# Moving q's half of a scaling from GpSimd to DVE in a pipelined attention layer

**Profile.** One profiled execution on the slowest core, in us unless ns is written; L12 is line 12 of the kernel. 1 busy time (PEld: TensorE's weight loads), 2 busy tenths in 40 slices (PEclk: granted clock), 3 DMA queues, 4 the chain that ended last, 5 costly groups with the idle time before them and its releaser, 6 DMA issues.

```text
span 861.9 us, 14167 instructions
## 1 busy us (share of the span) xinstructions
PE 738.1 (86%) x5560; PEld 520.5 (60%) x5560; DVE 533.6 (62%) x1156; ACT 395.1 (46%) x526; POOL 377.2 (44%) x266
## 2 busy tenths in 40 slices
PE   0998588999997999996789999976776999998676
PEld 0676456777765667774356677763334667777443
DVE  5398888149697442313468888853344698887443
ACT  0646012464621255442456677642234676775221
POOL 2114520011441040202878899921434699995210
PEclk9999799999999999998799999999897899999899
DMA  9700000000000000000001111100000011110000
GB/s 279 227 1 0 1 1 0 1 1 2 1 1 1 1 0 1 2 1 0 13 13 27 31 34 36 30 2 0 7 6 7 20 26 39 27 39 14 1 20 30
DMA packets 18535, 20.30 MB, mean 24 GB/s; under 512 B 1907, under 2 KB 12838, under 8 KB 18470
## 3 DMA queue, kind: packets, MB, share of 16 engines
q1 hardware_dynamic: 18470, 19.39, 8.4%
HBM read 10.88 MB, written 1.05 MB: 14 GB/s over the span
## 4 chain that ended last, share of the span: by engine, by line
PE 68%; DVE 19%; ACT 6%; issue 4%; POOL 1%; DMA 1%; SPq 0%; DVEq 0%; ACTq 0%; POOLq 0%
PE ps L1284 10%; PE ps L1275 10%; PE ps L1168 9%; PE ps L1316 7%; PE ps L1356 3%; PE ps L1551 3%; PE ps L1404 3%; PE ps L1384 3%; PE ps L1540 2%; PE ps L1235 2%; PE ps L1322 2%; PE ps L1541 2%; DVE mx L1025 2%; DVE arena L841 2%; DVE W L1029 2%
## 5 line engine op out<-in xcount | busy, mean ns | idle before, releaser
L1284 PEld LDWEIGHTS ps<-W,arena 128*128 128x128 f32 x1024 | 135.9, 194 | 64.7 <-issue 59.2
L754 ACT ACTIVATE arena<-ps,colv 128x512 f32<-128x512 f32 x128 | 87.3, 687 | 184.9 <-PE ps L1275 184.7
L1284 PE MATMUL ps<-W,arena 128*128 128x128 f32 x1024 | 136.5, 277 | 3.3 <-DVE x L988 1.7
L1275 PE MATMUL ps<-arena,W 128*128 128x512 f32 x256 | 134.2, 608 | 0.7 <-ACT arena L754 0.7
L577 POOL TENSOR_SCALAR arena<-arena,colv 128x512 f32<-128x512 f32 x32 | 25.4, 794 | 208.8 <-PE ps L1275 201.9
L594 POOL TENSOR_TENSOR rn<-ssq,cst 128x16 f32<-128x16 f32 x32 | 93.8, 2931 | 14.0 <-DVE ssq L1019 11.6
L588 POOL TENSOR_TENSOR arena<-arena,tabs 128x512 f32<-128x512 f32 x64 | 90.3, 1431 | 16.3 <-ACT arena L693 16.3
L601 POOL TENSOR_TENSOR arena<-arena,rn 128x1024 f32<-128x1024 f32 x32 | 79.5, 2484 | 34.5 <-DVE arena L1010 30.5
L1001 DVE TENSOR_TENSOR arena<-arena,tabs 128x1024 f32<-128x1024 f32 x32 | 44.4, 1386 | 50.3 <-ACT arena L693 50.2
L1168 PE MATMUL ps<-cst,arena 128*128 128x128 f32 x352 | 51.6, 286 | 23.4 <-DVE arena L841 17.9
L1316 PE MATMUL ps<-wqkv,arena 128*128 128x512 f32 x128 | 65.7, 638 | 5.7 <-ACT arena L684 3.3
(11 more groups left out here) (168 smaller groups left out, 1368.3 us busy)
## 6 DMA issues: line engine op xcount, KB each, us to landing
arena<-arena SPq DMA_DIRECT2D x56, 130.0 KB, 2.3
W<-in_L_ffn_W SPq DMA_DIRECT2D x1, 2048.0 KB, 9.2
W<-in_L_ffn_W SPq DMA_DIRECT2D x8, 256.0 KB, 6.8
wqkv<-in_L_ffn_wqkv SPq DMA_DIRECT2D x1, 1536.0 KB
x<-in_x SPq DMA_DIRECT2D x2, 512.0 KB, 6.8
out<-x SPq DMA_DIRECT2D x4, 256.0 KB, 2.2
w<-in_L_ffn_w SPq DMA_DIRECT2D x1, 682.0 KB
rows<-in_rows SPq DMA_DIRECT2D x1, 516.0 KB
```

Source lines behind the costliest of these rows:

```text
L754: a.activation(ring[:, n % 2, f * N:(f + 1) * N], bank_h(i), ACT.Gelu, bias=b1c[:, n % E, f:f + 1]).then_inc(gelu_done, 1)
L1275: mm(bank_h(j), W1[:, n % E, f * P:(f + 1) * P], xe[:, n % 2], start=True, stop=True).then_inc(h0_done, 1)
L1284: last = mm(cols(bank_y(m), f), ring[:, m % 2, c * N + f * P:c * N + (f + 1) * P], W2[:, m % E, c, :], start=(c == 0), stop=(c == FC - 1))
```

**Timings so far.**

- median time: 865.21 us (862.17 to 867.02, 3 runs)
- the profiled execution: time, span: 863.91 us, 861.9 us
- PE busy: 738.1 us (86%)
- DVE busy: 533.6 us (62%)
- ACT busy: 395.1 us (46%)
- POOL busy: 377.2 us (44%)
- chain that ended last: PE 68%, DVE 19%, ACT 6%, issue 4%, POOL 1%

**Computes.**

```python
def _layer(x, wqkv, qs, ksc, wo, lg, lb, w1, b1, w2, b2):
    h = shift_token(x)
    q, k, v = jnp.split(h @ wqkv, 3, axis=-1)        # to 8 heads of 64 each
    q = l2norm(q) * qs                               # t / norm(t) over a head's 64
    k = l2norm(k) * ksc
    q, k = rotary_xpos(q, k)                         # q*cos*scale + rotate_half(q)*sin*scale, k with 1/scale
    o = local_attention(q, k, v)                     # windows of 64, softmax over the own and the one before
    x = x + o @ wo
    ...                                              # feed-forward part
```

**Change tried.** One operation of GpSimd on 128 x 1024 values becomes two of half the size, one on each engine. On DVE, q's half stands between the first rotation product of one tile and the maximum of another; k's half stays where the whole stood. The wait of the transposes is split in two.

```diff
-STEP_DVE = (("rotate", 1), ("rotate1", 0), ("less_max", 2), ("sums", 0), ("normalise", 3), ("updated", 4))
-STEP_POOL = (("inverse_norms", 1), ("scale", 1), ("rotate2", 0))
+STEP_DVE = (("rotate", 1), ("rotate1", 0), ("scale_q", 1), ("less_max", 2), ("sums", 0), ("normalise", 3), ("updated", 4))
+STEP_POOL = (("inverse_norms", 1), ("scale_k", 1), ("rotate2", 0))
...
-                def scale(b, l, t):
+                def scale_k(b, l, t):
                     k = tile_number(b, l, t)
                     pool.wait_ge(rot_sum, k + 1)
                     pool.wait_ge(rn_ready, k + 1)
-                    qk = front["t1"][:, b % 2].rearrange("p (g d) -> p g d", d=D1)
-                    g.tensor_tensor(qk, qk, bc(rn[:, b % 2], 2, D1), ALU.mult).then_inc(rotated, 1)
+                    keys = front["t1"][:, b % 2, 512:1024].rearrange("p (g d) -> p g d", d=D1)
+                    g.tensor_tensor(keys, keys, bc(rn[:, b % 2, H1:2 * H1], 2, D1), ALU.mult).then_inc(k_scaled, 1)
...
+                def scale_q(b, l, t):
+                    k = tile_number(b, l, t)
+                    dve.wait_ge(rot_sum, k + 1)
+                    dve.wait_ge(rn_ready, k + 1)
+                    q = front["t1"][:, b % 2, 0:512].rearrange("p (g d) -> p g d", d=D1)
+                    v.tensor_tensor(q, q, bc(rn[:, b % 2, 0:H1], 2, D1), ALU.mult).then_inc(q_scaled, 1)
...
                 def transpose_qk(b, l, t):
                     k = tile_number(b, l, t)
-                    pe.wait_ge(rotated, k + 1)
-                    for i, (bank, done, moved) in enumerate(((Q_BANK, q_transposed, q_moved), (K_BANK, k_transposed, k_moved))):
+                    for i, (bank, scaled, done, moved) in enumerate(((Q_BANK, q_scaled, q_transposed, q_moved), (K_BANK, k_scaled, k_transposed, k_moved))):
+                        pe.wait_ge(scaled, k + 1)
                         free(bank)
```

More of the change, by code:

```diff
@@ L406, in build @@
         ss_ready = sem("ss_ready"); rn_ready = sem("rn_ready"); rot2_ready = sem("rot2_ready")
-        rot_sum = sem("rot_sum"); rotated = sem("rotated"); v1_done = sem("v1_done"); v1_ready = sem("v1_ready")
+        rot_sum = sem("rot_sum"); q_scaled = sem("q_scaled"); k_scaled = sem("k_scaled"); v1_done = sem("v1_done"); v1_ready = sem("v1_ready")
         v_marked = sem("v_marked")
@@ L640, in _ @@
                         inverse_norms(i, *rest)
-                    if name == "scale":
-                        scale(i, *rest)
+                    if name == "scale_k":
+                        scale_k(i, *rest)
                     if name == "last_expert":
@@ L1117, in _ @@
                                         lin(1), ALU.add).then_inc(x_l1, 1)
+                    if name == "scale_q":
+                        scale_q(i, *rest)
                     if name == "sums":
```

**Outcome.** Change in run time: +3.1%.

The changed kernel takes 890.33 us (median of 5 runs, 888.77 to 894.41) against 865.21 us before: a ratio of 1.031, with a 95% interval of 1.0275 to 1.0346. Its profiled execution is the longest of the five, at 894.41 us (span 892.4 us).

A forecast was written before the change was run, and what follows sets the result against it. TensorE bounds the step at 8.51 us, but the change lengthens DVE's loop to 9.52 us: 18 us over 18 steps, plus about 4 for filling and draining, gives 887 us (869 to 895, 8 chances in 10).

The forecast's parts named there:

- What bounds the step: In most layer steps TensorE is busy all 8.51 us, GpSimd 8.26, DVE 7.41; relieving GpSimd gains nothing by itself.
- The loop: Through DVE, from one subtraction of the maximum to the next: 7.94 us, so 0.57 us of slack against 8.51.
- Who goes first: At the first rotation product's end on DVE, k's waiting GpSimd scaling goes first, for 0.89 us; q's part and maximum follow.
- The size in a full step: Loop becomes 7.94 + 0.89 + 0.69 = 9.52 us, 1.01 over 8.51; over 18 steps 18 us.
- q's own part: q's scaling on DVE adds half the product's 1.22 us plus a 0.08 gap, 0.69 us: by itself just over the slack.
- Filling and draining: The steps of filling and draining the layers add about 4 us to the loss.
- The strongest other way: q's scaling goes ahead of k's, loop near 8.6 us, shorter GpSimd filling work compensates: 865 us; within 0.5% had 0.14.

**Why the time came out as predicted, and where a term was off.**

What was predicted: 887 us, slower, because q's scaling on DVE enters a loop with little slack and there waits behind k's scaling on GpSimd. Measured: 890.33 us against 865.21, 3.1% slower. **The main cause is that DVE's scaling of q has to wait until GpSimd's scaling of k is done, inside the loop that sets the step: the full step goes from 8.51 to 9.23 us, and with only the order of the two turned round, k behind q, it is 8.51 us again and the kernel takes 866.14 us.** The full steps make up 13.2 us of the loss; with the order turned round most of the rest is gone too.

- *What bounds the step.* Said: TensorE, full in 8.51 us, with GpSimd's relief worth nothing. Right: GpSimd's busy time in a step fell from 8.26 to 7.58 us, and nothing was gained. With k behind q GpSimd is busy for 6.41 us only, with the same operations, so over 1 us of the 7.58 was waiting; and even there the step is 8.51 us.
- *The loop.* Said: the output's projection waits for the subtraction of the maximum, and from one subtraction to the next it takes 7.94 us, a slack of 0.57. Right: the chain of the changed kernel runs through exactly this loop, closed in 9.22 us. In the full steps the projection used to start 0.77 us after the subtraction's end; now it starts 0.14 after it.
- *Who goes first.* Said: the inverse lengths come while the first product runs, so k's scaling already waits when the product ends, goes first, and takes 0.89 us. Right: k's scaling started 0.36 us into the product and ended 0.89 us after it. The Trainium skill, "SBUF — State Buffer", section "Who interferes with whom", puts down as a rule that a DVE instruction with two SBUF inputs contends with a GpSimd instruction that reads SBUF; by its section "SBUF: two separate sides", the one that starts first holds the shared ports for the whole instruction. The trace agrees in both directions: where DVE was first by 0.04 us, q's scaling took 0.69 us and k's 1.56; where k's was first, q's took 1.53. The maximum, whose input is in PSUM, does not take part in this: with k behind q it ran beside k's scaling and took 1.22 us, as in the kernel before.
- *The size in a full step.* This is the term that was mis-sized: 0.89 for the wait and 0.69 for q's own part (half of the product's 1.22 us and a gap of 0.08), 1.01 us per step over TensorE's bound after the slack. Measured: 0.72. The maximum starts 1.29 us later than it used to: the wait is 0.81 of it, and q's own part 0.48. The gap of 0.08 us between the product's end and the maximum's old start was in the loop already, and was counted again in the wait; and q's part was given such a gap too, where the maximum in fact starts 0.08 us before q's scaling has ended, and that scaling ends 0.55 us after k's, not 0.61. So the 17 intervals between full steps cost 13 us, where 18 steps were to cost 18.
- *q's own part.* Said: by itself, 0.69 us, it would be just over the slack. Not so: with k behind q the maximum starts 0.43 us later than before, and the subtraction still ends 0.34 us before the projection starts.
- *Filling and draining.* Said: about 4 us. Measured in the two traces: 11.6 us (3.9 filling the first layer, 6.2 between the layers and filling the second, 0.4 draining, 1.2 behind the last subtraction). The traces show the same wait in the steps of filling, there in part behind the second rotation product of GpSimd: q's scaling took 1.76 us. With k behind q the first layer was filled 4.5 us faster than in the changed kernel, and the way between the layers and through filling the second took 5.5 us less. Of these 5.5 a part can be the clock's (a mean of 0.90 there in the changed kernel, 0.92 with k behind q); how much is open, and so is the 1.2 at the end, where the change has no operation. The two misses, 5 us too much and 8 too little, nearly cancel, so that 887 came as near as it did is in part luck.
- *The strongest other way.* Said: q goes first and the kernel ends at 865 us. In the full steps that order did not come by itself; enforced by one wait, it gave 866.14 us.

Two more runs bound the cause. With DVE scaling one head of q instead of eight, the operation still took 1.07 us, the step 8.76 us and the kernel 874.4 us: of the loss of 25 us, 9 to 12 stay with an eighth of the work (9 against the 865.21 us of before, 12 against the 862.83 us of the runs beside it). With GpSimd's scaling twice as wide, 0.86 us longer, the step grew by 0.86 us to 10.09, and the kernel to 910.01 us.

**What to carry to other kernels.**

Before work goes from GpSimd to DVE, look at which GpSimd operation waits or runs at the place where it would stand: here the two took turns when the DVE operation had both inputs in SBUF, as GpSimd's had, and the wait showed as a long operation, not as idle time (1.53 us for one that takes 0.68 alone). If the new operation is on the critical loop, let it go first by a wait on the other engine, where that one has slack; here the same operations in the other order were worth 22 to 24 us. And sum a loop by starts of operations, not by durations plus gaps: here neighbours on DVE overlapped by 0.08 us.

**What the runs showed of the hardware.**

- In these runs the turn went to the one that asked first, operation by operation. GpSimd's second product is two operations: where its first half was waiting, q's scaling came behind that half and ahead of the second (the three ended at 483.93, 484.48 and 485.62 us), and both halves together took 4.00 us instead of 2.50.
- A DVE operation on 64 columns that waited ended 0.08 us after GpSimd's; one on 512 columns 0.55 us after it. Narrowing it took off its own time, but none of the wait.
